# Two PSUM banks for the output projection and new orders in the last six half steps of attention

## The chip, the cores and the metric

One Trainium2 chip. The same program runs on 8 cores, each on one of 8 batch entries of 2048 x 1024, with no exchange between cores. The time is the device time of the slowest core in microseconds.

## The reference

One post-layernorm transformer layer on `x[8, 2048, 1024]`: chunked attention, then the last of 8 experts, weighted by its router probability (biases are inputs, too).

```python
q, k, v = heads(x @ Wqkv.T)                     # 16 heads of 64
scores = einsum(qc, kc) * scale * lam           # within chunks of 256 positions
out = softmax(scores) @ vc                      # 8 chunks per entry
x = layernorm(x + out @ Wout.T + bout)
...
probs = softmax(x @ Wr.T)
h = gelu(x @ W1[7] + b1[7])                     # 1024 -> 4096
x = layernorm(x + (h @ W2[7] + b2[7]) * probs[:, 7:8])
```

## The kernel before

Five engines run five programs written out by hand, held together by semaphores; each engine takes its instructions in the order written. Attention is 68 half steps `i` (`HS`). Half step `i` handles score unit `u = i - 2` (of 64: two heads, 256 positions), and in the same half step the tail of unit `u - 2`. A unit goes through:

- TensorE `score_pair(g)` (units 2g and 2g+1), VectorE `row_max`, ScalarE `exp_part` x4 (semaphore `ex`), VectorE `reciprocal` (`rc`), GpSimd four scalings of `pex` by `rr`, line 377 (`psc`);
- TensorE `p_transpose(u)` into the one transpose bank `tr_ps`, VectorE `pt_out` (copy to `pts`, semaphore `tr_out`), TensorE `av_pair` for two units, ScalarE `av_out`.

The output projection is 32 units of eight 512-column matmuls: `wo_unit(w)` gives half `jh = w % 2` of token tile `t = w // 2`. All of them use PSUM bank `b7_ps`; the bank comes free when VectorE's `z1_half(w)`, line 989, has added it to the residual `xa(t)` (`b7_out`; GpSimd's `add_bout` has put in the bias, `xb`). `z1_stats(w)` takes the tile's statistics, ScalarE's `rstd_rows`, GpSimd's `nmr_1` and ScalarE's `ln1_act`, line 818, make the normalized tile in `x1bf` (two buffers). Tiles 0 to 8 are transposed by a DMA, tiles 9 to 15 by TensorE, `x1_transpose(t)`, line 437, through `tr_ps`, and copied out by VectorE, `x1_out`. `ln1_act(11)` overwrites the buffer that `x1_transpose(9)` reads, and waits for it.

`WO_HS` says in which half step each `wo_unit` stands: 20 to 23 in half steps 63 to 66. The list order of users of a bank (`TR_USERS`, `B6_USERS`, `B7_USERS`) gives the semaphore counts. Bank `b6_ps` serves q and v, and has no user after q 31 in half step 62 until the feed-forward part.

The feed-forward part: `h_unit(gi, f)` is eight 512-column matmuls into one of four chunks of `sc_ps`; ScalarE's `gelu`, line 838, reads it. h 0 and 1 (`gi` = 0) wait for the exps of unit 62, h 2 and 3 for those of unit 63, and h `f` from 4 on for `gelu(f - 4)`. On ScalarE the first gelu stands behind `ln1_act(11)`. h units 4 to 31 follow with `wo_unit` 24 to 31 and `x1_transpose` 11 to 15 between them, then y units and the other three groups.

What the engines have in half steps 63 to 67, in order:

- TensorE: p 59, wo 20, av 29; p 60, score 31, wo 21; p 61, wo 22, av 30; wo 23, p 62, x1 transpose 9, h 0; p 63, h 1, av 31, x1 transpose 10, h 2, h 3.
- VectorE: pt_out 59, z1_half 20, reciprocal 61, z1_stats 20; pt_out 60, row_max 62 and 63, z1_half 21, reciprocal 62, z1_stats 21; pt_out 61, z1_half 22, reciprocal 63, z1_stats 22; pt_out 62, z1_half 23, z1_stats 23, x1_out 9; pt_out 63, x1_out 10.
- GpSimd: in half step 65 `nmr_1(10)`, one DMA of w2 (`image_dma`), the scaling of unit 63, `add_bout(12)`; in 67 `nmr_1(11)`.

Of the kernel before, what the change touches and what calls it, by code (L numbers as in the profile page):

```python
# [10 lines left out]
ALU = mybir.AluOpType  # L11
# [13 lines left out]
NU = 64  # L25
# [18 lines left out]

WO_HS = [21 + 2 * w for w in range(16)] + [53, 57, 59, 61, 63, 64, 65, 66]
WO_BY_HS = {i: w for w, i in enumerate(WO_HS)}

LN1_HS = [WO_HS[2 * t + 1] + 1 for t in range(12)]
LN1_BY_HS = {i: t for t, i in enumerate(LN1_HS)}
Z1_STEP = {(i + 1) // 2: t for t, i in enumerate(LN1_HS[:11])}  # L50
X1_DMA = 9
X1_STEP = {(i + 1) // 2 + 1: t for t, i in enumerate(LN1_HS[:X1_DMA])}
X1_BY_HS = {66: 9, 67: 10}

SLOT = [(t + 2) % 6 for t in range(NT)]
TURN = [SLOT[:t].count(SLOT[t]) for t in range(NT)]
# [8 lines left out]
TR_USERS = []  # L65
B6_USERS = []
B7_USERS = []
for i in range(HS):
    g, odd = divmod(i, 2)
    if i >= 4:  # L70
        TR_USERS.append(("t", i - 4))
    if not odd:
        if g < NP:
            B6_USERS.append(("q", g))
            B7_USERS += [("l", g), ("k", g)] if g else [("k", g)]
    else:
        if g == 0:
            B6_USERS.append(("v", 0))
        if 0 < g < NP - 1:
            B6_USERS.append(("v", g + 1))  # L80
    if i in WO_BY_HS:
        B7_USERS.append(("wo", WO_BY_HS[i]))
    if i in X1_BY_HS:
        TR_USERS.append(("x1", X1_BY_HS[i]))
B7_USERS += [("wo", w) for w in range(24, 32)]
TR_USERS += [("x1", t) for t in range(11, 16)]
TR_AT = {b: n + 1 for n, b in enumerate(TR_USERS)}
B6_AT = {b: n + 1 for n, b in enumerate(B6_USERS)}
B7_AT = {b: n + 1 for n, b in enumerate(B7_USERS)}
# [2 lines left out]
def build_nc():  # L92
# [95 lines left out]
    def xa(t, jh=None):  # L188

        buf, o = (xring, SLOT[t] * 1024) if SLOT[t] < 4 else (xres, (SLOT[t] - 4) * 1024)  # L190
        if jh is None:
            return buf[:, o:o + 1024]
        return buf[:, o + jh * 512:o + jh * 512 + 512]
# [8 lines left out]
    def rows(d, t):  # L202
        return bass.AP(d, t * 128 * 1024, [[1024, 128], [1, 1024]])
# [92 lines left out]

    def z1_store(e, t):
        e.wait_ge(sem["b7_out"], B7_AT[("wo", 2 * t + 1)])
        e.dma_start(rows(z1_d, t), xa(t)).then_inc(sem[f"z_st{SLOT[t]}"], 16)

    def xa_load(e, t):
# [34 lines left out]
    def gpsimd_program(e):  # L336
        wq_load(e, 0)
        e.iota(iota[:, :], [[1, 512]], base=0, channel_multiplier=0,
               allow_small_or_imprecise_dtypes=True).then_inc(sem["iota"], 1)
        xt_load(e, 0, 2)  # L340
        wk_load(e, 0)
        xt_load(e, 0, 3)
        wv_load(e, 0)
        wq_load(e, 1)
        wk_load(e, 1)
        wv_load(e, 1)
        for j in range(2, 4):
            wq_load(e, j)
            wk_load(e, j)
        wv_load(e, 2)  # L350
        wv_load(e, 3)
        for j in range(4, 8):
            wq_load(e, j)
            wk_load(e, j)
        for n in range(4):
            xt_load(e, 1, n)
        for n in range(4):
            wo_load(e, n)
        for i in range(HS):
            g, odd = divmod(i, 2)  # L360
            u = i - 2

            if x_chunk_at(i) is not None:
                s, n = x_chunk_at(i)
                if n == 0:
                    e.wait_ge(sem["b6_mm"], B6_AT[("q", 8 * (s - 2) + 7)])
                    e.wait_ge(sem["b7_mm"], B7_AT[("k", 8 * (s - 2) + 7)])
                xt_load(e, s, n)
            if i in LN1_BY_HS:
                nmr_1(e, LN1_BY_HS[i])  # L370
            if 14 <= i < 66:
                image_dma(e, i - 14)
            if 0 <= u < NU:
                e.wait_ge(sem["rc"], u + 1)
                for j in range(4):
                    q = pex[:, (u % 4) * 1024 + j * 256:(u % 4) * 1024 + j * 256 + 256]
                    k = e.tensor_scalar(q, q, rr[:, (u % 2) * 4 + j:(u % 2) * 4 + j + 1], 1.0, ALU.mult, ALU.mult)  # L377
                k.then_inc(sem["psc"], 1)
            if i >= 17 and i % 4 == 1:
                add_bout(e, (i - 17) // 4)  # L380
        for t in range(13, 16):
            add_bout(e, t)

        e.wait_ge(sem["b7_out"], B7_AT[("k", 31)])
        e.wait_ge(sem["tr_mm"], TR_AT[("t", 63)])
        e.wait_ge(sem["av_mm"], 32)
        for f in range(12):
            e.dma_start(w2sb[:, f * 1024:f * 1024 + 1024],
                        bass.AP(w2_d, f * 128 * C, [[C, 128], [1, 1024]])).then_inc(sem[f"w2_in{f // 4}"], 16)
        for t in range(12, 16):  # L390
            nmr_1(e, t)
# [26 lines left out]
    def tensor_program(e):  # L418
# [124 lines left out]
        def wo_unit(w):  # L543
            s, r = divmod(w, 8)
            tt, jh = divmod(r, 2)
            b7_bank(("wo", w))
            if r == 0:
                e.wait_ge(sem["av_out"], 8 * s + 8)
            for cc in range(8):
                if w < 2 and cc % 4 == 0:  # L550
                    e.wait_ge(sem[f"wo{2 * jh + cc // 4}"], 16)
                o = (s % 2) * 4096 + cc * 512 + tt * 128
                i = mm(b7_ps[:, :], aoT[:, o:o + 128], woT[:, jh * 4096 + cc * 512:jh * 4096 + cc * 512 + 512], cc == 0, cc == 7)
            i.then_inc(sem["b7_mm"], 1)

        def score_pair(g):
            e.wait_ge(sem["b6_out"], B6_AT[("q", g)])
# [113 lines left out]
        for i in range(HS):  # L671
            g, odd = divmod(i, 2)
            u = i - 2
            if i == 64:
                p_transpose(u - 2)
            if 0 <= u < NU and not odd:
                score_pair(u // 2)
            first = odd and i not in WO_BY_HS and i - 1 not in X1_BY_HS
            if first and 0 <= u - 2 < NU:
                p_transpose(u - 2)  # L680
            if not odd and 0 < g < NP:
                lam_rows(g)
            if not odd and 0 < g < NP:
                q_unit(g)
            if odd:
                if g == 0:
                    v_unit(0)
                if g + 1 < NP:
                    v_unit(g + 1)
            if i == 66:  # L690
                wo_unit(WO_BY_HS[i])
            if not first and 0 <= u - 2 < NU and i != 64:
                p_transpose(u - 2)
            if not odd and 0 < g < NP:
                k_unit(g)
            if i in WO_BY_HS and i != 66:
                wo_unit(WO_BY_HS[i])
            if i == 67:
                h_unit(0, 1)
            if 0 <= u - 2 < NU and (u - 2) % 2:  # L700
                av_pair((u - 2) // 2)
            if i in X1_BY_HS:
                x1_transpose(X1_BY_HS[i])

            if i == 66:
                h_unit(0, 0)
            if i == 67:
                h_unit(0, 2)
                h_unit(0, 3)

        for f in range(4, 32):
            h_unit(0, f)
# [177 lines left out]
    def vector_program(e):  # L890
# [13 lines left out]
        for i in range(HS):  # L904
            g, odd = divmod(i, 2)
            u = i - 2
            if i == 64:
                pt_out(e, u - 2)
            if 0 <= u < NU and not odd:
                row_max(e, u)  # L910
                row_max(e, u + 1)
            if 0 <= u - 2 < NU and i != 64:
                pt_out(e, u - 2)
            if not odd:
                if g < NP:
                    k_out(e, g)
            elif g < 3:
                lam_split(e, g + 1)
            if i in WO_BY_HS:
                z1_half(e, WO_BY_HS[i])  # L920
            if 0 <= u < NU:
                e.wait_ge(sem["ex"], u + 1)
                if u >= 2:
                    e.wait_ge(sem["psc"], u - 1)
                e.reciprocal(rr[:, (u % 2) * 4:(u % 2) * 4 + 4], sm[:, (u % 2) * 4:(u % 2) * 4 + 4]).then_inc(sem["rc"], 1)  # L925
            if i in WO_BY_HS:
                z1_stats(e, WO_BY_HS[i])
            if i in X1_BY_HS:
                x1_out(e, X1_BY_HS[i])
        for w in range(24, 32):  # L930
            z1_half(e, w)
            z1_stats(e, w)
# [51 lines left out]

    def z1_half(e, w):
        t, jh = divmod(w, 2)
        e.wait_ge(sem["b7_mm"], B7_AT[("wo", w)])
        e.wait_ge(sem["xb"], t + 1)
        e.tensor_tensor(xa(t, jh), b7_ps[:, :], xa(t, jh), ALU.add).then_inc(sem["b7_out"], 1)  # L989

    def z1_stats(e, w):
        t, jh = divmod(w, 2)
        e.wait_ge(sem["b7_out"], B7_AT[("wo", w)])
        if t:
            e.wait_ge(sem["mv"], t)
        e.bn_stats(bns[:, jh * 6:jh * 6 + 6], xa(t, jh)).then_inc(sem["bn"], 1)  # L996
        if jh:
            e.wait_ge(sem["bn"], w + 1)
            e.bn_aggr(mv[:, 2 * t:2 * t + 2], bns[:, 0:12]).then_inc(sem["mv"], 1)
# [142 lines left out]
```

## Time and profile before

| what | us |
|---|---|
| runs | 779.5, 829.23, 780.84; median 780.84 |
| profiled execution, its own time | 780.0 |
| its span on the slowest core (core 6) | 778.5 |
| the other cores' spans | 775.2 to 778.5 |
| half step 63 to h unit 4 | about 293.7 to 318.2 of the span |

The profiled execution is 1.5 us longer than the slowest core's span, and 0.84 us below the median. The granted TensorE clock is 1.00 in all stages around the change.

### The profile page before, as it was taken

The page shows a single profiled execution, that of the slowest core. Times are in us where ns is not written, and L with a number is a line of the kernel's source. Part 1 is how long each engine was busy: PE and PEld are TensorE (multiplying, and loading weights), DVE is VectorE, ACT ScalarE, POOL GpSimd, SP SyncE. Part 2 cuts the span into 40 slices and gives each one's busy share as a digit, 9 for nine tenths or more (in the row PEclk, how much of TensorE's full clock was granted, in tenths as well). Part 3 has the DMA queues.
Part 4 walks back from the last instruction along what each step waited for, and adds up shares of the span by engine and source line. Part 5 has one row for each costly group of instructions (what it writes and reads, how often), then busy time and mean ns, then how long its engine had stood idle before and what let it go on. Part 6 is the DMA issues. An engine that isn't in the chain of part 4 may idle for free.

```text
span 778.5 us, 13126 instructions; the slowest of 8 cores (775.2 to 778.5 us)
## 1 busy us (share of the span) xinstructions
PE 751.4 (97%) x4207; PEld 362.3 (47%) x4284; DVE 324.8 (42%) x624; ACT 335.7 (43%) x850; POOL 215.7 (28%) x395
## 2 busy tenths in 40 slices
PE   7999999999999997999999999999999999999996
PEld 2554555555555553444444444444444444444442
DVE  3675566666666667255054500145200253200333
ACT  5677767777777676422211143300234100334010
POOL 8254776666666666430000000000000000000000
PEclk8999999999999999999999999999999999999999
DMA  9998697678766579899812210012200022100021
GB/s 158 170 163 168 131 167 120 141 142 153 140 123 132 95 152 252 238 170 286 275 36 75 75 34 1 1 54 82 82 0 1 1 83 81 55 1 1 28 81 55
DMA packets 38226, 81.76 MB, mean 105 GB/s; under 512 B 12944, under 2 KB 13072, under 8 KB 37008
## 3 DMA queue, kind: packets, MB, share of 16 engines
q0 software_dynamic: 14688, 28.84, 25.4%
q1 hardware_dynamic: 23328, 51.55, 20.9%
q10 hardware_dynamic: 144, 0.52, 0.4%
q8 instruction: 37, 0.61, 0.3%
q14 instruction: 29, 0.24, 0.1%
HBM read 90.60 MB, written 30.41 MB: 155 GB/s over the span
## 4 chain that ended last, share of the span: by engine, by line
PE 92%; issue 2%; DVE 2%; ACT 2%; DMA 1%; DVEq 0%; ACTq 0%
PE b_ps L420 40%; PE sc_ps L420 31%; PE av_ps L420 10%; PE tr_ps L420 7%; PE tr_ps L583 3%; ACT pex L843 1%; DMA lc_sb<-lc 1%; DVE nm L952 0%; PE tr_ps L437 0%; ACT x1bf L818 0%; DVE pts L948 0%; DVE lamrow L967 0%; ACT vtok L875 0%; DVE lamq L972 0%; DVE bns L996 0%
## 5 line engine op out<-in xcount | busy, mean ns | idle before, releaser
L420 PE MATMUL sc_ps<-x1T,w1r 128*128 128x512 bf16 x749 | 167.5, 379 | 1.0
L838 ACT ACTIVATE hT<-sc_ps,cst_sb 128x512 bf16<-128x512 f32 x128 | 87.5, 687 | 173.3 <-PE sc_ps L420 173.2
L377 POOL TENSOR_SCALAR pex<-pex,rr 128x256 bf16<-128x256 bf16 x256 | 119.1, 480 | 107.1 <-DVE rr L925 106.6
L843 ACT ACTIVATE pex<-sc_ps,nm 128x256 bf16<-128x256 f32 x256 | 118.4, 489 | 18.5 <-DVE nm L952 17.0
L420 PE MATMUL b_ps<-xT,wqkvT 128*128 128x512 bf16 x510 | 120.7, 379 | 4.9 <-issue 4.6
L420 PEld LDWEIGHTS sc_ps<-x1T,w1r 128*128 128x128 bf16 x768 | 74.7, 98 | 89.2 <-issue 0.4
L420 PE MATMUL b_ps<-w2sb,hT 128*128 128x512 bf16 x502 | 111.3, 379 | 0.5
L1054 DVE SCALAR_TENSOR_TENSOR xres<-bbc,p,xres 128x1024 f32<-128x1024 f32 x16 | 20.5, 1279 | 155.1 <-ACT xres L887 155.1
L952 DVE TENSOR_REDUCE nm<-sc_ps 128x4 f32<-128x1024 f32 x64 | 74.9, 1211 | 11.3 <-PE sc_ps L420 10.9
L420 PEld LDWEIGHTS b_ps<-w2sb,hT 128*128 128x128 bf16 x512 | 50.2, 98 | 60.4
L420 PEld LDWEIGHTS b_ps<-xT,wqkvT 128*128 128x128 bf16 x512 | 48.4, 98 | 50.1 <-issue 1.9
L887 ACT ACTIVATE xres<-xres,nmr,rstd 128x1024 f32<-128x1024 f32 x16 | 19.4, 1234 | 116.1 <-DMA xres<-z1d 116.1
L420 PE MATMUL b_ps<-woT,aoT 128*128 128x512 bf16 x255 | 60.3, 379 | 2.2 <-DVE xring L989 1.4
L420 PE MATMUL b_ps<-wqkvT,xT 128*128 128x512 bf16 (+1 forms) x272 | 58.6, 360 | 0.3 <-ACT qT L857 0.3
L948 DVE COPY pts<-tr_ps 128x1024 bf16<-128x1024 bf16 x64 | 43.8, 684 | 32.8 <-PE tr_ps L583 32.7
L420 PE MATMUL tr_ps<-w2sb,hT 128*128 128x512 bf16 x250 | 56.4, 379 | 0.3
L843 ACT ACTIVATION_READ_ACCUMULATOR pex<-sc_ps,nm 128x1 f32 x256 | 56.7, 221 | 0.0
L420 PE MATMUL av_ps<-w2sb,hT 128*128 128x512 bf16 x252 | 56.3, 379 | 0.2
L420 PE MATMUL sc_ps<-x1T,w1f 128*128 128x512 bf16 x250 | 55.6, 379 | 0.4 <-issue 0.2
L583 PEld LDWEIGHTS tr_ps<-identbf,pex 128*128 128x128 bf16 x512 | 33.6, 98 | 17.1 <-issue 3.3
L583 PE MATMUL tr_ps<-identbf,pex 128*128 128x128 bf16 x512 | 39.0, 219 | 1.2 <-DVE pts L948 1.2
L420 PEld LDWEIGHTS av_ps<-w2sb,hT 128*128 128x128 bf16 x256 | 25.0, 98 | 30.3
(110 smaller groups left out, 612.4 us busy)
## 6 DMA issues: line engine op xcount, KB each, us to landing
w1img<-w POOLq DMA_DIRECT2D x32, 256.0 KB, 5.5
xres<-z1d SPq DMA_DIRECT2D x16, 512.0 KB, 3.3
out<-xres SPq DMA_DIRECT2D x32, 256.0 KB, 2.2
w1r<-w1img SPq DMA_DIRECT2D x3, 2048.0 KB, 19.4
xring<-x SPq DMA_DIRECT2D x10, 512.0 KB, 5.6
z1d<-xring SPq DMA_DIRECT2D x10, 512.0 KB, 5.1
w2img<-w POOLq DMA_DIRECT2D x20, 256.0 KB, 5.2
w2sb<-w2img SPq DMA_DIRECT2D x5, 1024.0 KB, 14.4
```

What stands on the lines that cost most here:

```text
L377: k = e.tensor_scalar(q, q, rr[:, (u % 2) * 4 + j:(u % 2) * 4 + j + 1], 1.0, ALU.mult, ALU.mult)
L420: return e.matmul(out, lhsT, rhs, start=start, stop=stop, skip_group_check=True)
L583: i = e.transpose(tr_ps[:, d:d + 128], pex[:, o:o + 128], identbf[:, :])
L838: e.activation(hT[:, f * 512:f * 512 + 512], sc_ps[:, (n % 4) * 512:(n % 4) * 512 + 512], AF.Gelu, bias=cst[:, f:f + 1], scale=1.0).then_i ...
L843: return e.activation(pex[:, (u % 4) * 1024 + j * 256:(u % 4) * 1024 + j * 256 + 256], sc_ps[:, (u % 2) * 1024 + j * 256:(u % 2) * 1024 + ...
L887: e.activation(xf(t), xf(t), AF.Identity, bias=nmr[:, t:t + 1], scale=rstd[:, t:t + 1]).then_inc(sem["x1id"], 1)
L948: e.tensor_copy(pts[:, (v % 2) * 1024:(v % 2) * 1024 + 1024], tr_ps[:, :]).then_inc(sem["tr_out"], 1)
L952: e.tensor_reduce(nm[:, (u % 2) * 4:(u % 2) * 4 + 4], ap(sc_ps, 2048, 128, 0, (u % 2) * 1024, (256, 4), (1, 256)), AX.X, ALU.max, negate=T ...
L1054: e.scalar_tensor_tensor(xf(t), bbc[:, :], p, xf(t), ALU.mult, ALU.add).then_inc(sem["xb2"], 1)
```

## The change

`wo_unit` 20 and 22 write `b6_ps` in place of `b7_ps`, with the waits and increments that belong to that bank, `z1_half`, `z1_stats` and `z1_store` too. The orders in half steps 63 to 67 become:

- TensorE: p 59, wo 20, av 29; p 60, score 31, wo 21; p 61, wo 22, av 30; wo 23, p 62, h 0; p 63, h 1, av 31, h 2, x1 transpose 9, h 3, x1 transpose 10. So both x1 transposes come behind p 63 in `tr_ps`.
- VectorE: in half step 64 pt_out 61 goes in front of z1_half 21; in 65 reciprocal 63 goes in front of z1_half 22; x1_out 9 and 10 come last.
- GpSimd: in half step 65 the scaling of unit 63 comes first, then `image_dma`, then `nmr_1(10)`, then `add_bout(12)`.

```diff
+WO_IN_B6 = (20, 22)
...
-X1_BY_HS = {66: 9, 67: 10}
...
     if i in WO_BY_HS:
-        B7_USERS.append(("wo", WO_BY_HS[i]))
-    if i in X1_BY_HS:
-        TR_USERS.append(("x1", X1_BY_HS[i]))
+        (B6_USERS if WO_BY_HS[i] in WO_IN_B6 else B7_USERS).append(("wo", WO_BY_HS[i]))
 B7_USERS += [("wo", w) for w in range(24, 32)]
-TR_USERS += [("x1", t) for t in range(11, 16)]
+TR_USERS += [("x1", t) for t in range(9, 16)]
...
         e.wait_ge(sem["b7_out"], B7_AT[("wo", 2 * t + 1)])
+        if 2 * t in WO_IN_B6:
+            e.wait_ge(sem["b6_out"], B6_AT[("wo", 2 * t)])
...
-            if i in LN1_BY_HS:
+            if i in LN1_BY_HS and i < 65:
                 nmr_1(e, LN1_BY_HS[i])
-            if 14 <= i < 66:
+            if 14 <= i < 65:
                 image_dma(e, i - 14)
...
                 k.then_inc(sem["psc"], 1)
+            if i == 65:
+                image_dma(e, i - 14)
+            if i in LN1_BY_HS and i >= 65:
+                nmr_1(e, LN1_BY_HS[i])
...
-            b7_bank(("wo", w))
+            if w in WO_IN_B6:
+                b6_bank(("wo", w))
+            else:
+                b7_bank(("wo", w))
...
-            if i in WO_BY_HS and i != 66:
+            if i in WO_BY_HS and i < 65:
                 wo_unit(WO_BY_HS[i])
...
+            if i == 65:
+                p_transpose(61)
+                wo_unit(22)
+                av_pair(30)
             if i == 66:
+                wo_unit(23)
+                p_transpose(62)
                 h_unit(0, 0)
             if i == 67:
+                p_transpose(63)
+                h_unit(0, 1)
+                av_pair(31)
                 h_unit(0, 2)
+                x1_transpose(9)
                 h_unit(0, 3)
+                x1_transpose(10)
...
-            if 0 <= u - 2 < NU and i != 64:
+            if i == 64:
+                pt_out(e, u - 1)
+            if 0 <= u - 2 < NU and i not in (64, 65):
                 pt_out(e, u - 2)
...
-            if i in WO_BY_HS:
+            if i in WO_BY_HS and i != 65:
                 z1_half(e, WO_BY_HS[i])
...
+            if i == 65:
+                z1_half(e, WO_BY_HS[i])
             if i in WO_BY_HS:
                 z1_stats(e, WO_BY_HS[i])
-            if i in X1_BY_HS:
-                x1_out(e, X1_BY_HS[i])
+        x1_out(e, 9)
+        x1_out(e, 10)
```

## Rows read from the trace of the kernel before

**Rows 1.** Page, part 1: busy us, share of the span, instructions
```profile
PE 751.4 (97%) x4207; PEld 362.3 (47%) x4284; DVE 324.8 (42%) x624; ACT 335.7 (43%) x850; POOL 215.7 (28%) x395
```

**Rows 2.** Waits of TensorE, 318 us to the end: total, times, longest
```profile
PE sc_ps L420 <- issue: 0.2, 1, 0.2
```

**Rows 3.** Timeline of TensorE: start, us, line, what, [idle before <-releaser]
```profile
293.65 0.61 PE L583 MATMUL tr_ps<-identbf,pex 128*128 128x128 bf16 x8
294.86 1.89 PE L420 MATMUL b_ps<-woT,aoT 128*128 128x512 bf16 x8 [0.60 <-DVE kT L982]
...
297.24 0.62 PE L583 MATMUL tr_ps<-identbf,pex 128*128 128x128 bf16 x8
...
302.09 1.89 PE L420 MATMUL b_ps<-woT,aoT 128*128 128x512 bf16 x8 [1.41 <-DVE xring L989]
305.05 0.63 PE L420 MATMUL av_ps<-pts,vtok 128*64 128x256 bf16 x8 [1.08 <-DVE pts L948]
305.61 1.90 PE L420 MATMUL b_ps<-woT,aoT 128*128 128x512 bf16 x8
307.35 0.61 PE L583 MATMUL tr_ps<-identbf,pex 128*128 128x128 bf16 x8
309.08 0.61 PE L437 MATMUL tr_ps<-identbf,x1bf 128*128 128x128 bf16 x8 [1.12 <-DVE pts L948]
...
313.70 0.63 PE L420 MATMUL av_ps<-pts,vtok 128*64 128x256 bf16 x8
314.26 0.62 PE L437 MATMUL tr_ps<-identbf,x1bf 128*128 128x128 bf16 x8
314.72 7.19 PE L420 MATMUL sc_ps<-x1T,w1r 128*128 128x512 bf16 x31
```

**Rows 4.** Timeline of VectorE, same columns
```profile
297.63 0.18 DVE L925 RECIPROCAL rr<-sm 128x4 f32<-128x4 f32 x1
...
299.00 2.34 DVE L952 TENSOR_REDUCE nm<-sc_ps 128x4 f32<-128x1024 f32 x2
301.26 0.68 DVE L989 TENSOR_TENSOR xring<-b_ps,xring 128x512 f32<-128x512 f32 x1
302.52 0.18 DVE L925 RECIPROCAL rr<-sm 128x4 f32<-128x4 f32 x1 [0.58 <-ACT pex L843]
303.04 0.69 DVE L996 BATCH_NORM_STATS2 bns<-xring 128x6 f32<-128x512 f32 x1 [0.34 <-issue]
...
304.01 0.69 DVE L948 COPY pts<-tr_ps 128x1024 bf16<-128x1024 bf16 x1
```

**Rows 5.** Timeline of ScalarE
```profile
297.25 0.21 ACT L843 ACTIVATION_READ_ACCUMULATOR pex<-sc_ps,nm 128x1 f32 x1
...
303.94 0.24 ACT L843 ACTIVATION_READ_ACCUMULATOR pex<-sc_ps,nm 128x1 f32 x1
...
314.90 1.24 ACT L818 ACTIVATE x1bf<-xring,nmr,rstd 128x1024 bf16<-128x1024 f32 x1
316.17 1.28 ACT L838 ACT_TABLE_LOAD   x1
317.46 2.42 ACT L838 ACTIVATE hT<-sc_ps,cst_sb 128x512 bf16<-128x512 f32 x4
```

**Rows 6.** Timeline of GpSimd
```profile
302.87 1.84 POOL L377 TENSOR_SCALAR pex<-pex,rr 128x256 bf16<-128x256 bf16 x4 [2.54 <-DVE rr L925]
307.01 0.27 POOL L399 TENSOR_SCALAR nmr<-mv,rstd 128x1 f32<-128x1 f32 x1 [2.30 <-ACT rstd L810]
307.41 0.56 POOL L408 DMA_DIRECT2D w2img<-w  x1
308.00 1.83 POOL L377 TENSOR_SCALAR pex<-pex,rr 128x256 bf16<-128x256 bf16 x4
```

**Rows 7.** GpSimd's scaling, all of line 377: ns min/median/max
```profile
L377 POOL TENSOR_SCALAR pex<-pex,rr x256: 467/473/905, 32.5 to 309.4; 128x256 bf16<-128x256 bf16 x128
```

**Rows 8.** Weight load issued at 286.43 us: count, KB, us to landing
```profile
w1r<-w1img SPq DMA_DIRECT2D x1, 2048.0 KB, 13.2
```

More of the change, by code:

```diff
@@ L552, in wo_unit @@
                 o = (s % 2) * 4096 + cc * 512 + tt * 128
-                i = mm(b7_ps[:, :], aoT[:, o:o + 128], woT[:, jh * 4096 + cc * 512:jh * 4096 + cc * 512 + 512], cc == 0, cc == 7)
-            i.then_inc(sem["b7_mm"], 1)
+                i = mm((b6_ps if w in WO_IN_B6 else b7_ps)[:, :], aoT[:, o:o + 128],
+                       woT[:, jh * 4096 + cc * 512:jh * 4096 + cc * 512 + 512], cc == 0, cc == 7)
+            i.then_inc(sem["b6_mm" if w in WO_IN_B6 else "b7_mm"], 1)
         def score_pair(g):
@@ L677, in tensor_program @@
                 score_pair(u // 2)
-            first = odd and i not in WO_BY_HS and i - 1 not in X1_BY_HS
+            first = odd and i < 64 and i not in WO_BY_HS
             if first and 0 <= u - 2 < NU:
@@ L689, in tensor_program @@
                     v_unit(g + 1)
-            if i == 66:
-                wo_unit(WO_BY_HS[i])
-            if not first and 0 <= u - 2 < NU and i != 64:
+            if not first and 0 <= u - 2 < NU and i < 64:
                 p_transpose(u - 2)
@@ L695, in tensor_program @@
                 k_unit(g)
-            if i in WO_BY_HS and i != 66:
+            if i in WO_BY_HS and i < 65:
                 wo_unit(WO_BY_HS[i])
-            if i == 67:
-                h_unit(0, 1)
-            if 0 <= u - 2 < NU and (u - 2) % 2:
+            if 0 <= u - 2 < NU and (u - 2) % 2 and i < 65:
                 av_pair((u - 2) // 2)
-            if i in X1_BY_HS:
-                x1_transpose(X1_BY_HS[i])
+            if i == 65:
+                p_transpose(61)
+                wo_unit(22)
+                av_pair(30)
             if i == 66:
+                wo_unit(23)
+                p_transpose(62)
                 h_unit(0, 0)
             if i == 67:
+                p_transpose(63)
+                h_unit(0, 1)
+                av_pair(31)
                 h_unit(0, 2)
+                x1_transpose(9)
                 h_unit(0, 3)
+                x1_transpose(10)
         for f in range(4, 32):
@@ L925, in vector_program @@
                 e.reciprocal(rr[:, (u % 2) * 4:(u % 2) * 4 + 4], sm[:, (u % 2) * 4:(u % 2) * 4 + 4]).then_inc(sem["rc"], 1)
+            if i == 65:
+                z1_half(e, WO_BY_HS[i])
             if i in WO_BY_HS:
                 z1_stats(e, WO_BY_HS[i])
-            if i in X1_BY_HS:
-                x1_out(e, X1_BY_HS[i])
+        x1_out(e, 9)
+        x1_out(e, 10)
         for w in range(24, 32):
@@ L986, in z1_half @@
         t, jh = divmod(w, 2)
-        e.wait_ge(sem["b7_mm"], B7_AT[("wo", w)])
         e.wait_ge(sem["xb"], t + 1)
-        e.tensor_tensor(xa(t, jh), b7_ps[:, :], xa(t, jh), ALU.add).then_inc(sem["b7_out"], 1)
+        if w in WO_IN_B6:
+            e.wait_ge(sem["b6_mm"], B6_AT[("wo", w)])
+            e.tensor_tensor(xa(t, jh), b6_ps[:, :], xa(t, jh), ALU.add).then_inc(sem["b6_out"], 1)
+        else:
+            e.wait_ge(sem["b7_mm"], B7_AT[("wo", w)])
+            e.tensor_tensor(xa(t, jh), b7_ps[:, :], xa(t, jh), ALU.add).then_inc(sem["b7_out"], 1)
     def z1_stats(e, w):
         t, jh = divmod(w, 2)
-        e.wait_ge(sem["b7_out"], B7_AT[("wo", w)])
+        if w in WO_IN_B6:
+            e.wait_ge(sem["b6_out"], B6_AT[("wo", w)])
+        else:
+            e.wait_ge(sem["b7_out"], B7_AT[("wo", w)])
         if t:
```

## The prediction

> **What bounds the kernel now.** I read the page's busy shares first: TensorE is busy for 97% of the span [rows 1], so only time in which it stands still, or is handed more work, can move the end. Then its waits by stretch: from 318 us to the end there is one, of 0.2 us [rows 2]. Whatever brings the first unit of that stretch, h 4, forward therefore brings the end forward as far, as long as nothing else comes late. Last its timeline around the change. It stands still four times: 0.60 us ahead of wo 20, for k's copy out of the one bank; 1.41 ahead of wo 22, for z1_half 21; 1.08 ahead of av 30, for pt_out 61; 1.12 ahead of x1 transpose 9, for pt_out 62 [rows 3]. That is 4.2 us, 0.5% of the run. The reason is seen on VectorE: two row_max (2.34 us) run from 299.00, z1_half 21 comes only at 301.26, and pt_out 61 at 304.01, behind a reciprocal and statistics that wait for other things [rows 4].
>
> **The work that stays.** No matmul is added or taken away. I write a chain of starts, at the pace of the rows: 1.74 us for a wo or h unit (305.61 to 307.35), 0.46 for eight transposes (314.26 to 314.72), 0.56 for an av (313.70 to 314.26) [rows 3]. From the row at 314.72, h 2 and h 3 take 3.46, so h 4 started at 318.18. This is the mark to beat.
>
> **Step 1, wo 20 in the other bank.** p 59 starts at 293.65; wo 20 no longer waits for k and can follow at 294.11 in place of 294.86 [rows 3], a gain of 0.75. I book none of it. What the next stage needs is row_max 62, which stands behind reciprocal 61, and that one waits for exps which end at 297.46 (297.25 + 0.21) [rows 5]; it started at 297.63 [rows 4], 0.17 later. ScalarE's exps are not touched by the edit, so 297.63 and 299.00 stay, and the row_max end at 301.3 with them.
>
> **Step 2, wo 22 in b6 and pt_out 61 ahead of z1_half 21.** Before, TensorE was free for wo 22 from about 300.6 (302.09 less its idle). Its bank is now free since z1_half 20, so it runs from 300.6 to 302.3. pt_out 61 takes z1_half 21's place at 301.26 and ends at 301.95. The old one ended at 304.70 and released av 30 at 305.05, 0.35 later [rows 3, 4]; the same gives 302.30. av 30 thus moves from 305.05 to 302.3 and ends at 302.9. z1_half 21, now second, ends at 302.55; wo 23 may go 0.15 later (as 301.94 to 302.09 before), at 302.7, and starts behind av 30: 302.9 to 304.6. Here 2.7 us are won. What is queued behind the moved pt_out on VectorE is z1_half 21 (later by 0.6) and reciprocal 62, which waits for its exps until 302.52 anyhow [rows 4], so the delay costs nothing; without that cover it would cost 0.6. The store of tile 10 on SyncE's queue, and the residual load of tile 15 behind it, go 0.6 later too; that load's first user is wo 30, behind fourteen h units and six wo units (35 us) after h 4.
>
> **Step 3, p 62 to h 0.** GpSimd's scaling of unit 62 began at 302.87, 0.35 behind reciprocal 62, and takes 1.84 [rows 6]; both stay. p 62 starts at 304.8 (0.2 of waiting) in place of 307.35, and h 0, with x1 transpose 9 out of its way, at 305.3. Its weights landed at 286.43 + 13.2 = 299.6 [rows 8], so no transfer is in the way. It ends at 307.0.
>
> **Step 4, unit 63.** Its exps end at 304.18 [rows 5]; reciprocal 63, no longer behind z1_half 22, runs at 304.35. GpSimd is free at 304.71 and takes the scaling at once; in the trace before it began at 308.00, behind nmr_1 (0.27, from 307.01) and the issue of a DMA (0.56) [rows 6]. Scaled at 306.6. On VectorE follow z1_half 22 (0.68), statistics (0.69, with 0.2 of dependency ahead) and pt_out 62 (0.69), ending at 306.8; p 63 is released at 307.05, as h 0 ends. p 63 to 307.5, h 1 to 309.25. pt_out 63 stands behind z1_half 23 and its statistics (some 1.7 us together), ends at 309.2 and releases av 31 at 309.55: a new wait of 0.3. av 31 to 310.1, h 2 to 311.85, x1 transpose 9 to 312.3, h 3 to 314.05, x1 transpose 10 to 314.5. The price on GpSimd is that nmr_1(10) and the w2 DMA now come behind the scaling: nmr_1(10) at 307.2 against 307.01, so ln1_act(10) is 0.2 late, which x1 transpose 10 (314.05) doesn't see; the DMA goes 0.8 us sooner.
>
> **Step 5, what is late next.** h 4 needs gelu 0, and gelu 0 stands on ScalarE behind ln1_act(11), which waits for x1 transpose 9, because that reads the same buffer. Before, x1 transpose 9 stood ahead of h 0 and this wait cost nothing; ScalarE then did ln1_act(11) from 314.90 (1.24), the table load from 316.17 (1.28) and gelu 0 from 317.46 (a quarter of 2.42) [rows 5]: ready at 318.07, just as h 4 needed it. Now: x1 transpose 9 done at 312.45 (its row lasts 0.15 beyond the next start), ln1_act(11) 312.55 to 313.8, table load to 315.1, gelu 0 to 315.75, h 4 at 315.85. TensorE, ready at 314.5, waits 1.35.
>
> The row prices the change of tables at 1.28 us, with 0.03 us ahead of it. The Trainium skill, "ScalarE: Activation LUTs", section "What ACT_TABLE_LOAD costs", gives about 1283 ns and 1380 ns of drain, 2.66 us for a switch; this trace shows the first and not the second. By the page h 4 would start at 317.2 and the change be worth 1.0 us.
>
> **Sum.** h 4 at 315.85 against 318.18: 2.3 us, of 3.7 that TensorE's own order would allow. Behind it the order and the work are as before. From the profiled execution's 780.0 this gives 777.7. The median of the runs shown is 0.8 above that execution and the lowest 0.5 below it, so the profiled one stands between them.
>
> **The rivals.**
> - *The gelu wait doesn't bind.* If x1 transpose 9 or ScalarE come sooner than I reckon (p 63 and av 31 follow VectorE's statistics, whose gaps I only carried over), TensorE runs through to 314.5: a gain of 3.7, 776.3. For it: before, gelu 0 was ready in the same tenth. Against it: the chain from x1 transpose 9 to h 4 is 3.55 us long by rows, while TensorE has 2.2 of work beside it. Chance 0.15.
> - *VectorE becomes the bound of unit 63.* Between reciprocal 63 and pt_out 63 stand seven VectorE steps. In the trace before, statistics 21 began at 303.04, 0.34 behind a reciprocal [rows 4]; with such a gap at three or four of them, p 63 and av 31 come 1 to 1.4 later, and so does x1 transpose 9. Gain 1.0 to 1.3, 778.9. Chance 0.22.
> - *GpSimd's scaling grows, and it ends slower.* Scalings 62 and 63 now run back to back beside VectorE's copies, additions and statistics. The longest of all scalings took 905 ns against a median of 473 [rows 7]. With all eight at that, scaling 62 ends at 306.5 and 63 at 310.1; p 63 starts 3.1 later, h 4 at 318.9: slower by 0.7, 780.7. It loses from the point where scaling 63 ends after 309.4. Against it: the scaling at 302.87 ran beside statistics and pt_out 61 and took 1.84 [rows 4, 6]. Chance 0.07. The Trainium skill, "SBUF — State Buffer", section on the shared port pair, holds that a VectorE operation in a two-port mode or with two SBUF inputs blocks GpSimd fully; the row just named shows no such hold.
>
> **How the numbers follow.** My forecast, 777.7, has 0.56. Its own range is 777.0 to 778.4, from the waits of 0.2 to 0.35 that I carried over. The rivals reach from 776.3 to 780.7; the lowest and the median run shown lie 1.3 apart, so 0.65 goes on the lower end, and above I stop at 780.2, which leaves out most of the slower case. All cases lie within 2% (15.6 us), about what a measurement of this kernel can tell from no change; the 4.2 us of standing still cap the gain, and a loss of that size would need a mechanism that no row shows: 0.98 for within, 0.01 on either side.
>
> **What would show it.** In the new profile wo 20 and wo 22 follow p 59 and p 61 with no wait; av 30 starts near 302.3 (counted as before, if the stages ahead haven't shifted), h 0 near 305.3, p 63 near 307.05; x1 transpose 9 near 311.85; and TensorE has a new wait ahead of h 4 for ScalarE's gelu, of about 1.3 us, with the table load on the chain that ended last. It is wrong if that wait is missing, if a scaling row is much over 1.84 us, if TensorE waits for VectorE between h 1 and h 2 by over 0.6 us, or if a wait shows up after h 4.

## The result, and the profile after

The changed kernel takes 776.52 us, median of 6 runs, against 779.52, median of 6 runs of the kernel before taken with them; the ratio is 0.9956, 95% interval 0.9941 to 0.997, a gain of 2.3 to 4.6 us. One run of each six was in the slow state (926.66 and 829.23 us); the medians count it, the ratio and its interval leave it out. The forecast was 777.7, with 775.6 to 780.2. The profiled span fell from 778.5 to 775.2 us, each on the slowest core of its profile.

The slowest core of the new profile (core 2) reaches p 59, the last instruction ahead of the change, at 292.39 us, the old one (core 6) at 293.65 [rows 3]. So I compare from p 59 on. TensorE of the changed kernel, core 2; the columns are those of [rows 3]:

```profile
292.39 0.61 PE L591 MATMUL tr_ps<-identbf,pex 128*128 128x128 bf16 x8
292.84 1.89 PE L424 MATMUL b_ps<-woT,aoT 128*128 128x512 bf16 x8
...
295.73 0.61 PE L591 MATMUL tr_ps<-identbf,pex 128*128 128x128 bf16 x8 [0.45 <-POOL pex L377]
...
299.13 1.89 PE L424 MATMUL b_ps<-woT,aoT 128*128 128x512 bf16 x8
301.02 0.63 PE L424 MATMUL av_ps<-pts,vtok 128*64 128x256 bf16 x8
301.58 1.90 PE L424 MATMUL b_ps<-woT,aoT 128*128 128x512 bf16 x8
303.93 0.61 PE L591 MATMUL tr_ps<-identbf,pex 128*128 128x128 bf16 x8 [0.45 <-POOL pex L377]
304.37 1.89 PE L424 MATMUL sc_ps<-x1T,w1r 128*128 128x512 bf16 x7
306.10 0.61 PE L591 MATMUL tr_ps<-identbf,pex 128*128 128x128 bf16 x8
...
310.66 0.61 PE L441 MATMUL tr_ps<-identbf,x1bf 128*128 128x128 bf16 x8
...
312.83 0.61 PE L441 MATMUL tr_ps<-identbf,x1bf 128*128 128x128 bf16 x8
314.75 3.61 PE L424 MATMUL sc_ps<-x1T,w1r 128*128 128x512 bf16 x16 [1.31 <-ACT hT L850]
318.20 1.89 PE L424 MATMUL b_ps<-woT,aoT 128*128 128x512 bf16 x8
```

The four waits of [rows 3] are gone; in their place stand two of 0.45 us for GpSimd's scalings and one of 1.31 for the first gelu, ahead of h 4 (314.75). All TensorE waits of the changed kernel from 313 us on (in total, times, longest):

```profile
PE sc_ps L424 <- ACT hT L850: 1.3, 1, 1.3
PE sc_ps L424 <- issue: 0.2, 1, 0.2
```

VectorE in the same stretch, answering to [rows 4]: pt_out 61 (299.98) now stands right behind row_max (297.72), and the row at 304.71 is pt_out 62.

```profile
296.35 0.18 DVE L939 RECIPROCAL rr<-sm 128x4 f32<-128x4 f32 x1 [0.82 <-ACT pex L855]
...
297.72 2.35 DVE L968 TENSOR_REDUCE nm<-sc_ps 128x4 f32<-128x1024 f32 x2
299.98 0.68 DVE L964 COPY pts<-tr_ps 128x1024 bf16<-128x1024 bf16 x1
300.58 0.68 DVE L1009 TENSOR_TENSOR xring<-b_ps,xring 128x512 f32<-128x512 f32 x1
301.59 0.18 DVE L939 RECIPROCAL rr<-sm 128x4 f32<-128x4 f32 x1 [0.33 <-issue]
...
304.71 0.69 DVE L964 COPY pts<-tr_ps 128x1024 bf16<-128x1024 bf16 x1
```

ScalarE (to [rows 5]): it waits 1.70 us for x1 transpose 9, then come ln1_act(11), the table load and the gelus. GpSimd (to [rows 6]): units 62 and 63 are scaled in one run of eight, then the w2 DMA and nmr_1(10).

```profile
311.37 1.24 ACT L830 ACTIVATE x1bf<-xring,nmr,rstd 128x1024 bf16<-128x1024 f32 x1 [1.70 <-PE tr_ps L441]
312.63 1.28 ACT L850 ACT_TABLE_LOAD   x1
313.92 2.42 ACT L850 ACTIVATE hT<-sc_ps,cst_sb 128x512 bf16<-128x512 f32 x4
```

```profile
301.94 3.66 POOL L377 TENSOR_SCALAR pex<-pex,rr 128x256 bf16<-128x256 bf16 x8 [2.89 <-DVE rr L939]
305.55 0.55 POOL L412 DMA_DIRECT2D w2img<-w  x1
306.14 0.27 POOL L403 TENSOR_SCALAR nmr<-mv,rstd 128x1 f32<-128x1 f32 x1
```

Microseconds from the start of p 59, the forecast against the new profile:

| start of | before | forecast | after |
|---|---|---|---|
| wo 20 | 1.2 | 0.5 | 0.45 |
| av 30 | 11.4 | 8.65 | 8.6 |
| p 62 | 13.7 | 11.15 | 11.5 |
| p 63 | 17.8 | 13.4 | 13.7 |
| x1 transpose 9 | 15.4 | 18.2 | 18.3 |
| h 4 | 24.6 | 22.2 | 22.4 |

The start of h 4 before is counted back from wo 24, as the next section says; the prediction, which counted forward, had it at 24.5.

### The profile page after: what moved, and what is told of

The parts are those of the page before. It is cut to its first block, busy times and chain, and to the rows that moved or that the text cites. A ratio compares the mean times of both kernels' runs of the same rounds, so it can differ in the third digit from the quotient of the medians.

```text
span 775.2 us, 13128 instructions; the slowest of 8 cores (772.4 to 775.2 us)
## 1 busy us (share of the span) xinstructions
PE 752.1 (97%) x4207; PEld 361.7 (47%) x4284; DVE 325.4 (42%) x624; ACT 335.6 (43%) x850; POOL 216.0 (28%) x395
## 4 chain that ended last, share of the span: by engine, by line
PE 92%; issue 2%; DVE 2%; ACT 1%; DMA 1%; POOL 0%; DVEq 0%; ACTq 0%; POOLq 0%
PE b_ps L424 40%; PE sc_ps L424 31%; PE av_ps L424 10%; PE tr_ps L424 7%; PE tr_ps L591 3%; DMA lc_sb<-lc 1%; ACT pex L855 1%; DVE nm L968 1%; POOL pex L377 0%; PE tr_ps L441 0%; DVE pts L964 0%; DVE lamrow L983 0%; DVE lamq L988 0%; DVE lamq L986 0%; ACT x1bf L830 0%
```

## The experiments

The measure is the stretch from p 59 to h 4 on TensorE, on each of the eight cores of the profiled execution. h 4's start is taken as that of wo 24 less two h units (3.46 us), which gives 24.6 to 24.7 for the kernel before and 22.3 to 22.4 for the changed one. Where the granted clock stays up, the cores of one kernel agree to 0.2 us, most to 0.1, while whole runs scatter by more than 1 us. wo 24 in the kernel before, on core 6 (in the changed kernel it is the row at 318.20 above):

```profile
321.74 1.89 PE L420 MATMUL b_ps<-woT,aoT 128*128 128x512 bf16 x8
```

| kernel | stretch, us | time against the kernel before, 95% interval |
|---|---|---|
| before | 24.6 to 24.7 | 1 |
| changed | 22.3 to 22.4 | 0.9956 (0.9941 to 0.9970) |
| banks alone | 25.9 to 26.3 | 1.0015 (1.0006 to 1.0025) |
| orders alone | 24.4, one core 25.75 | 0.9994 (0.9985 to 1.0004) |
| pt_out 61 late | 24.5 on three cores, 25.9 to 26.2 on five | 1.0017 (1.0007 to 1.0027) |
| banks alone, filled | 24.6 to 24.8 | 0.9999 (0.9989 to 1.0009) |
| wo 20 in b7 | 22.3 to 22.4 | 0.9971 (0.9960 to 0.9983) |
| GpSimd's old order | 23.2 to 23.3 | 0.9984 (0.9974 to 0.9993) |
| x1 transpose 9 ahead of h 2 | 20.9 | 0.9949 (0.9931 to 0.9967) |
| early table | 20.9 | 0.9951 (0.9935 to 0.9967) |
| h 0 ahead of p 62 | 20.4 | 0.9951 (0.9935 to 0.9966) |

**The banks alone.** The kernel before, with `WO_IN_B6 = (20, 22)` and the banks' waits as in the change, and no order changed.

> The kernel before with wo 20 and wo 22 in the second bank, all orders on all engines as before. My theory (the banks alone win nothing, since pt_out 61 on VectorE still comes behind z1_half 21, reciprocal 62 and statistics 21, and av 30 waits for it): wo 20 and wo 22 run without a wait, but av 30 starts where it started, and the stretch from p 59 to h 4 stays 24.5 us, within 0.2. Rival (the waits for the bank, 0.60 and 1.41 us, are won as such): 22.5.

The standstills for the bank went, and were not won. TensorE of core 3, the slowest: wo 22 follows p 61 at once, and then TensorE waits for pt_out 61 in one piece. What I had not expected is the next row: wo 23, eight matmuls of the same shape as those of wo 22, takes 2.92 us in place of 1.89 (2.8 to 3.6 over the cores).

```profile
300.87 1.89 PE L423 MATMUL b_ps<-woT,aoT 128*128 128x512 bf16 x8
305.53 0.63 PE L423 MATMUL av_ps<-pts,vtok 128*64 128x256 bf16 x8 [2.77 <-DVE pts L955]
306.09 2.92 PE L423 MATMUL b_ps<-woT,aoT 128*128 128x512 bf16 x8
308.81 1.06 PE L590 MATMUL tr_ps<-identbf,pex 128*128 128x128 bf16 x8
```

The view by stretches of the same core. Each line has the stretch, its length, the busy time and count of TensorE's matmuls, its weight loads, VectorE, ScalarE and GpSimd, and then the granted clock (1.00 is full speed), the busy share of the DMA engines and GB/s:

```profile
298.00:302.00 4.00, 4.00 (x32) 2.08 (x31) 3.91 (x6) 1.52 (x6) 2.35 (x5) 1.00 1.14 308
...
304.40:305.50 1.10, 0.00 (x0) 0.00 (x1) 1.10 (x3) 0.25 (x2) 0.78 (x2) 1.00 0.88 196
305.50:307.00 1.50, 1.47 (x12) 0.79 (x13) 1.05 (x3) 0.75 (x2) 0.00 (x0) 0.94 1.13 277
307.00:309.00 2.00, 2.00 (x7) 0.80 (x6) 0.00 (x0) 1.33 (x3) 1.34 (x4) 0.50 0.91 191
309.00:311.00 2.00, 0.88 (x10) 0.65 (x8) 0.96 (x2) 0.15 (x1) 2.00 (x4) 0.69 1.05 267
311.00:315.00 4.00, 3.98 (x30) 2.17 (x31) 2.51 (x5) 0.50 (x2) 3.26 (x3) 1.00 0.94 267
```

After the standstill the clock was granted at 0.50, 1.2 GHz in place of 2.4, for some us, on all eight cores. If that is the whole loss, the theory's 24.5 would be left without it, which the next run tests; with it the banks alone are slower than the kernel before, by measurement too. The expectation held for the mechanism and missed the clock.

**The same, with the standstill filled.** Eight matmuls whose result nobody uses run behind wo 22:

```diff
             if i in WO_BY_HS and i != 66:
                 wo_unit(WO_BY_HS[i])
+            if i == 65:
+                b7_bank(("wo", 23))
+                for cc in range(8):
+                    mm(b7_ps[:, :], aoT[:, cc * 512:cc * 512 + 128], woT[:, cc * 512:cc * 512 + 512], True, True)
```

> The kernel with the second bank alone (orders as before), with eight more 512-column matmuls behind wo 22 that write wo 23's bank, as soon as it is free, and are overwritten by wo 23: they leave the output as it is and add 1.7 us of work inside the 2.77 us in which TensorE stood still ahead of av 30. In the kernel with the banks alone the granted clock fell behind that standstill to 0.5 of full speed, 1.2 GHz, on all eight cores, wo 23 took 2.9 to 3.2 us in place of 1.9, and the stretch from p 59 to h 4 was 25.9 to 26.3 us. Theory (the standstill lets the clock fall, and that is the whole loss): the clock stays 1.00, wo 23 takes 1.9 and the stretch is 24.4 to 24.7 in spite of more work. Rival (wo 23 is slow for another reason, such as its bank or its operands): 25.9 to 26.3 as without them.

Core 1, the slowest: 16 matmuls (wo 22 and the filling), a wait of 1.19 in place of 2.77 (1.03 to 1.19 over the cores), and wo 23 at its usual 1.90.

```profile
299.37 3.62 PE L423 MATMUL b_ps<-woT,aoT 128*128 128x512 bf16 x16
304.18 0.63 PE L423 MATMUL av_ps<-pts,vtok 128*64 128x256 bf16 x8 [1.19 <-DVE pts L959]
304.74 1.90 PE L423 MATMUL b_ps<-woT,aoT 128*128 128x512 bf16 x8
```

The granted clock is 1.00 on all eight cores from 296 to 310 us, and the whole loss is gone on all of them. The standstill with the fall of the clock behind it is shown as the cause, and the second bank by itself as worth nothing.

**pt_out 61 late.** The changed kernel with one move on VectorE undone:

```diff
-            if i == 64:
-                pt_out(e, u - 1)
-            if 0 <= u - 2 < NU and i not in (64, 65):
+            if 0 <= u - 2 < NU and i != 64:
                 pt_out(e, u - 2)
```

> The changed kernel with pt_out 61 back at its old place on VectorE: behind z1_half 21, reciprocal 62 and statistics 21. My theory: av 30 starts about 2.7 us later than in the changed kernel, p 62 and all behind it about 2.1 later (part of it is covered by the wait for GpSimd's scaling of unit 62), and the stretch from p 59 to h 4 is 24.3 to 24.6 us: this one move carries the whole gain. Rival (the order on TensorE, h 0 ahead of the x1 transposes, carries a part of its own): the stretch is 23.0 to 23.9.

Three cores show 24.5, as expected: without this move at most 0.2 us of the gain is left. All eight stand still for 2.75 to 2.77 us ahead of av 30; on five of them the granted clock fell to 0.50 (1.2 GHz) behind it, and these lose another 1.4 to 1.7. av 30 and wo 23 on core 2, the slowest, where it fell:

```profile
304.41 0.63 PE L424 MATMUL av_ps<-pts,vtok 128*64 128x256 bf16 x8 [2.76 <-DVE pts L962]
304.97 3.36 PE L424 MATMUL b_ps<-woT,aoT 128*128 128x512 bf16 x8
```

wo 23 on core 0, where it stayed at 1.00, behind the same wait of 2.76:

```profile
302.05 1.90 PE L424 MATMUL b_ps<-woT,aoT 128*128 128x512 bf16 x8
```

**The orders alone.** `WO_IN_B6 = ()` in the changed kernel.

> The changed kernel with all output projections in the one bank again: the new orders alone. My theory (the second bank and the new place of pt_out 61 are worth something only together): wo 22 waits about 2.3 us for z1_half 21, which now comes behind pt_out 61, wo 23 waits 0.6 for z1_half 22, p 62 starts 2.1 later than in the changed kernel, and the stretch from p 59 to h 4 is 24.3 to 24.6 us where the granted clock stays up (22.4 in the changed kernel, 24.5 before); if a standstill of 2.3 us lets the clock fall as one of 2.77 did, 25 to 26. Rival (the orders carry the gain by themselves): 22.4 to 23.2.

24.4 on seven cores, as expected, with shorter waits than I had put: wo 22 waits 1.95 us for its one bank (2.3 expected) and wo 23 0.39 (0.6). On core 1, the slowest, the granted clock fell to 0.50 and wo 22 took 3.24.

```profile
301.66 3.24 PE L424 MATMUL b_ps<-woT,aoT 128*128 128x512 bf16 x8 [1.95 <-DVE xring L1009]
```

Bank alone nothing (by the filled run), orders alone 0.3, both together 2.3: putting pt_out 61 first pays only because wo 22 no longer needs z1_half 21, which the move pushes back.

**wo 20 in b7.** `WO_IN_B6 = (22,)` in the changed kernel.

> The changed kernel with only wo 22 in the second bank; wo 20 waits for k's copy again. My theory (step 1 of the prediction is worth nothing, since reciprocal 61 and the row_max behind it wait for exps that are not touched): a wait of 0.6 us ahead of wo 20 comes back, the wait ahead of p 60 (0.45) goes, and the stretch from p 59 to h 4 is 22.3 to 22.6 us, as in the changed kernel (22.4). Rival (every wait of TensorE in this stretch counts): 22.9 to 23.0.

Core 7, the slowest: the wait of 0.64 is back ahead of wo 20, that for GpSimd ahead of p 60 (295.81) is gone, and the stretch is that of the changed kernel. wo 20's move is worth nothing.

```profile
293.43 1.89 PE L424 MATMUL b_ps<-woT,aoT 128*128 128x512 bf16 x8 [0.64 <-DVE kT L998]
...
295.81 0.62 PE L591 MATMUL tr_ps<-identbf,pex 128*128 128x128 bf16 x8
```

**GpSimd's old order.** In half step 65 `nmr_1(10)` and `image_dma` go ahead of the scaling again (the hunk of the diff on `gpsimd_program` undone).

> The changed kernel with GpSimd's old order in half step 65: nmr_1(10) and the w2 DMA ahead of the scaling of unit 63. My theory: that scaling ends 1.1 us later than in the changed kernel, p 63 waits for it and starts about 0.8 later, and the stretch from p 59 to h 4 is 23.1 to 23.3 us (22.4 in the changed kernel). Rival (p 63 is held by VectorE's pt_out 62 in any case, so GpSimd's order is worth nothing): 22.4.

p 63 waits for the scaling, 0.73 us on core 2, the slowest, and the stretch grows by 0.9. The wait for gelu 0 stays 1.31: it hangs on x1 transpose 9, which moves along.

```profile
307.27 0.61 PE L587 MATMUL tr_ps<-identbf,pex 128*128 128x128 bf16 x8 [0.73 <-POOL pex L377]
...
315.92 3.62 PE L420 MATMUL sc_ps<-x1T,w1r 128*128 128x512 bf16 x16 [1.31 <-ACT hT L846]
```

**x1 transpose 9 ahead of h 2.** In half step 67 of the changed kernel `x1_transpose(9)` and `h_unit(0, 2)` change places.

> Measure: from the start of p 59 to the start of h 4 on TensorE, 24.5 us in the kernel before, 22.4 in the changed one, where h 4 waits 1.31 us for gelu 0. This kernel puts x1 transpose 9 ahead of h 2 in place of behind it. My theory (ScalarE's chain x1 transpose 9, ln1_act(11), table load, gelu 0 sets h 4): the chain starts 1.73 us sooner, gelu 0 is ready at about the time TensorE is through, the wait falls from 1.3 to at most 0.1, the stretch is 21.0. Rival (the chain's start is set by GpSimd's nmr_1(11) or by av_out 31, not by the transpose): the wait shrinks by less than 0.7 and the stretch is 21.7 or more. Time against the kernel before: 0.994 by the theory.

The wait is gone: core 5, the slowest, goes from x1 transpose 9 through h 2, h 3 and x1 transpose 10 to h 4 without a stop.

```profile
309.41 0.62 PE L441 MATMUL tr_ps<-identbf,x1bf 128*128 128x128 bf16 x8
309.87 3.62 PE L424 MATMUL sc_ps<-x1T,w1r 128*128 128x512 bf16 x16
313.32 0.61 PE L441 MATMUL tr_ps<-identbf,x1bf 128*128 128x128 bf16 x8
313.77 3.62 PE L424 MATMUL sc_ps<-x1T,w1r 128*128 128x512 bf16 x16
```

**Early table.**

```diff
                 rstd_rows(e, LN1_BY_HS[i])
+            if i == 67:
+                e.activation(lnt[:, 3:4], posb[:, 4:5], AF.Gelu)
```

> The changed kernel with one gelu of a single column, on an unused column, on ScalarE right behind rstd_rows(11) (its result is used by nobody). My theory: the table load of 1.28 us moves into the 1.7 us in which ScalarE waits for x1 transpose 9; gelu 0 comes 1.2 to 1.3 us sooner, the wait ahead of h 4 is at most 0.1 and the stretch from p 59 to h 4 is 21.1 us (22.4 in the changed kernel). Rival 1 (a switch of tables costs 2.66 us, of which 1.4 lies outside the load's own row): av_out 31 and ln1_act(11) slip by about 1 us and the stretch is 21.5 to 22. Rival 2 (the wait ahead of h 4 is not ScalarE's): no change, 22.4.

ScalarE of core 6, the slowest: the load has moved ahead of av_out 31 into time in which the engine waited, and the first gelus follow ln1_act(11) at once. One row for the load, 1.28 us, and the next activation starts 0.01 behind its end; ahead of h 4 no wait is left.

```profile
310.31 1.28 ACT L771 ACT_TABLE_LOAD   x1
311.60 0.20 ACT L771 ACTIVATE lnt<-posb 128x1 f32<-128x1 f32 x1
311.71 0.57 ACT L897 CAST aoT<-av_ps 128x512 bf16<-128x512 f32 x1
313.38 1.24 ACT L832 ACTIVATE x1bf<-xring,nmr,rstd 128x1024 bf16<-128x1024 f32 x1 [1.10 <-PE tr_ps L441]
314.52 2.40 ACT L852 ACTIVATE hT<-sc_ps,cst_sb 128x512 bf16<-128x512 f32 x4
```

**h 0 ahead of p 62**, with the early table:

```diff
             if i == 66:
                 wo_unit(23)
-                p_transpose(62)
                 h_unit(0, 0)
+                p_transpose(62)
             if i == 67:
-                p_transpose(63)
                 h_unit(0, 1)
-                av_pair(31)
+                p_transpose(63)
                 h_unit(0, 2)
+                av_pair(31)
                 x1_transpose(9)
```

> A version meant to beat both: the changed kernel with the table load early (one gelu of a column behind rstd_rows(11)), h 0 ahead of p 62, h 1 ahead of p 63, h 2 ahead of av 31 and x1 transpose 9 right behind av 31. Theory: the h units fill the waits for GpSimd's scaling of unit 62 (0.45) and for gelu 0 (1.31), the stretch from p 59 to h 4 is 20.2 to 20.6 us against 22.4 in the changed kernel and 24.5 before. Rival (p 62 and p 63, 1.3 to 1.7 us later, make VectorE and ScalarE's ln1_act(11) late by as much): a wait ahead of h 4 comes back, 21.0 to 22. Time against the kernel before: 0.994 to 0.995.

20.4 on all cores, 1.9 less than the changed kernel: the shortest stretch of all. By whole runs it is 0.9951 of the kernel before, clear of it, but its interval overlaps that of the changed kernel. Of the waits in the stretch, the one ahead of p 60 (0.45) remains. TensorE of core 4, the slowest: h 4 and h 5 without a wait, then wo 24.

```profile
312.33 3.61 PE L424 MATMUL sc_ps<-x1T,w1r 128*128 128x512 bf16 x16
315.78 1.89 PE L424 MATMUL b_ps<-woT,aoT 128*128 128x512 bf16 x8
```

Three of the moves were not undone one by one: the x1 transposes behind p 63 on TensorE, reciprocal 63 ahead of z1_half 22 and x1_out 9 and 10 last on VectorE. What each of them is worth is not shown. The prices found don't add up to the gain either (2.1 for pt_out 61, 0.9 for GpSimd's order, 2.3 for all), since each was taken with the rest in place.

## Why the prediction was right

The size and the places were right: 2.3 us forecast for the stretch, 2.3 to 2.4 measured, core by core. By its steps:

- *Step 1*, wo 20 worth nothing: shown by wo 20 in b7, to 0.1 us. I had not seen the wait for GpSimd ahead of p 60 that took the place of the old one; it costs nothing, since VectorE's chain pins the stage (reciprocal 61 waits 0.82 for the exps, row at 296.35).
- *Step 2*, pt_out 61 first: shown as necessary by pt_out 61 late, and wo 22's bank as its condition by the orders alone. That the move would leave reciprocal 62 untouched was wrong by 0.35: it ran 3.87 behind the row_max start against 3.52 before, with 0.33 of issue behind z1_half 21 (row at 301.59). By the prediction's own numbers there was no slack for that: z1_half 21 ended at 302.55, and the reciprocal was to start at 302.52. p 62 came 0.4 later than forecast for it.
- *Steps 3 and 4*: GpSimd's new order is worth 0.9, shown by undoing it; the step had not priced it by itself. The new wait of 0.3 ahead of av 31 did not come: pt_out 63, for which av 31 was to wait, started at 307.14 and ended 15.4 us behind the start of p 59, as forecast (15.55), and TensorE, itself 0.3 late at p 63, came to av 31 behind it. So this wait took up the error of step 2: x1 transpose 9 started within 0.1 us of the forecast.
- *Step 5*, gelu 0 late next: shown, by a wait of 1.31 in the row. The forecast's 1.35 is counted from the start at which TensorE could have gone on, 0.46 behind that of x1 transpose 10 (row at 312.83); counted so, the wait is 1.46. The chain that ended last runs through the table load, as forecast. Two experiments that share nothing but this chain, one bringing its start forward and one taking the table load out of it, each removed the wait, and the stretch fell by 1.4 to 1.5.
- *The rivals.* That the gelu wait doesn't bind, that VectorE's gaps grow by 1 us, and that GpSimd's scalings grow (3.66 us for eight, where twice 1.84 is 3.68) all fell. On the table load, the Trainium skill's "ScalarE: Activation LUTs", section "What ACT_TABLE_LOAD costs", would add a drain of 1380 ns; no row shows it, and by an estimate from it the stretch would have been 23.6 us. It was 22.4, so the measurement decides here: 1.28 us. That GpSimd's scalings did not grow says nothing of the hold named in that rival: the operations of VectorE beside them (rows at 301.59 to 304.71 and the statistics between them) read at most one operand from SBUF, any other from PSUM.
- *The cap.* The prediction takes the 4.2 us of waits in the rows as all that can be won. That is too low: a row of eight transposes lasts 0.61 and the next start can come 0.46 behind, so a wait behind one is 0.15 longer than its row says. The last experiment won 4.2 and still has one wait.
- *The time.* 777.7 starts from the profiled execution's 780.0; the median taken with the change was 779.52, which is 0.5 of the 1.2 us between 777.7 and 776.52. The other 0.7 is less than the scatter of whole runs.

What the stretch doesn't explain is the rest of the 3.3 us between the two profiled spans. 1.26 us lies ahead of p 59 (293.65 against 292.39), where the two programs are the same; from h 4 to the end both take 460.2 to 460.5 us. In the profile before, p 59 starts at 290.3 to 293.7 us by core; the four cores above 293 had a granted clock of 0.73 or 0.74 from 10 to 20 us, the other four 1.00. The median over cores was 292.0 there, 290.6 in the profile after, and 290.7 to 291.5 in the nine others. On the four late cores TensorE stands still for 2.9 to 3.7 us just ahead of that, until 8.7 to 9.5 us into the span, for a result of ScalarE (`h`, line 737); on the other four it waits at most 1.2 there. So the profile before started late, by chance as far as the runs show; why that wait differs from core to core is open. The timed ratios of the changed kernel, 0.9956, and of wo 20 in b7, 0.9971, with the same stretch, have intervals that overlap; 2.3 us of 779.5 would be 0.9970, the upper end of the first.

## What to carry to other kernels

A second PSUM bank paid here only with a new order on the engine that empties the banks: each alone gave at most 0.3 us and both gave 2.3. So look at what that engine does between two uses of a bank before adding one. When a wait is removed, follow the chain of the unit that comes next on every engine: here the next late thing was a table load that had been covered before with nothing to spare, and moving either end of its chain won 1.4 to 1.5 us, over half of what the change won. A stretch between two instructions, read on all cores, settles here what whole runs, at 1 us of scatter, cannot.

## What the runs showed of the hardware

One standstill of TensorE of 2.76 us in this busy stretch was followed by a granted clock of 0.50 (1.2 GHz) on 8 of 8 cores in one kernel (banks alone) and 5 of 8 in another (pt_out 61 late), and one of 1.95 us on 1 of 8 in a third (orders alone). Each time the stretch lost 1.3 to 1.7 us, against cores or a kernel with the clock at 1.00. With the first of them filled, down to 1.03 to 1.19 us, it stayed at 1.00 on 8 of 8. The kernel before stands still about as long in all in this stretch (4.2 us, against 4.3 with the banks alone), but in pieces of at most 1.43 us, and its clock is 1.00 throughout the stretch on all cores. So merging two short waits into one can cost more than the second wait did. Which cores drop out, in kernels where not all do, the runs don't show.

A table load took 1.28 us and nothing beside it: with the early table it ends at 311.59, and the next activation starts at 311.60.
